# The place of a projection within its slot, on TensorE and on ScalarE

### What is the reference?

```python
q = (inputs @ Wq.T).reshape(b, l, H, DH)          # H = 16 heads, DH = 64
k = (inputs @ Wk.T).reshape(b, l, KV, DH)         # KV = 4
v = (inputs @ Wv.T).reshape(b, l, KV, DH)
q = _rms_norm(q, q_norm_w).transpose(0, 2, 1, 3)
k = _rms_norm(k, k_norm_w).transpose(0, 2, 1, 3)
...                                               # rotary embedding of q and k
scores = jnp.einsum('bhqd,bhkd->bhqk', q, k)
attn = jax.nn.softmax(scores.astype(jnp.float32), axis=-1).astype(q.dtype)
out = jnp.einsum('bhqk,bhkd->bhqd', attn, v)
out = out.transpose(0, 2, 1, 3).reshape(b, l, H * DH)
return out @ Wo.T
...
x = x + s * g            # g: silu of a mixture of experts on the same input
...                      # layer 1: windowed attention (16 heads of 8), an MLP,
                         # and an FFN with FP4 blocks as its gate
```

### What was edited?

On TensorE the projection of a slot moves from ahead of the slot's scores to behind the transposes, the sums, the product with V and the turning of the same slot. On ScalarE the wait for the projection and its two copies (the squares and V) move from ahead of the slot's exponential to right behind it, still ahead of the copy of the transposes. The list of bank uses is put in the same order, so some uses get another bank and another predecessor. VectorE's and GpSimd's programs, and all operations, stay as they are.

```diff
@@ Plan.__init__
         for n in range(SLOTS_A):
-            if n in self.proj:
-                uses.append(("proj", self.proj[n]))
             if main and n < UNITS and n % 2 == 0:
                 uses += [("scores", n), ("scores", n + 1)]
...
             if n in self.turn:
                 uses.append(("turned", self.turn[n]))
+            if n in self.proj:
+                uses.append(("proj", self.proj[n]))
@@ ScalarE, layer0
+                            u = n if plan.main else -LAG_O - 1
+                            if 0 <= u < UNITS:
+                                act.wait_ge(s.neg_max, u + 1)
+                                if u >= NP:
+                                    act.wait_ge(s.pt_psum, u - NP + 1)
+                                act.activation(PR[:, u % NP, :], PS[:, plan.bank("scores", u), :], ACT.Exp,
+                                               bias=NMX[:, u:u + 1], accum_out=SUM[:, u:u + 1]).then_inc(s.exp_done, 1)
                             if n in plan.proj:
...
                                 act.activation(VE[:, g % 2, p % NT, 0:DH], PS[:, bank, GH * DH:GW], ACT.Copy)\
                                     .then_inc(s.v_ready, 1)
-                            u = n if plan.main else -LAG_O - 1
-                            if 0 <= u < UNITS:
-                                act.wait_ge(s.neg_max, u + 1)
-                                if u >= NP:
-                                    act.wait_ge(s.pt_psum, u - NP + 1)
-                                act.activation(PR[:, u % NP, :], PS[:, plan.bank("scores", u), :], ACT.Exp,
-                                               bias=NMX[:, u:u + 1], accum_out=SUM[:, u:u + 1]).then_inc(s.exp_done, 1)
@@ TensorE, layer0
                         for n in range(SLOTS_A):
-                            if n in plan.proj:
-                                p = plan.proj[n]
-                                g, t = p // NT, p % NT
-                                if plan.ahead and n >= NEXT:
-                                    pe.wait_ge(s.xt_ready, 1)
-                                bank = take("proj", p)
-                                pe.matmul(PS[:, bank, 0:GW], XNT[:, t * P:(t + 1) * P], WQKV[:, g % KV, :],
-                                          start=True, stop=True).then_inc(s.proj_psum, 1)
...
                                 last.then_inc(s.turned_psum, 1)
+                            if n in plan.proj:
+                                p = plan.proj[n]
+                                g, t = p // NT, p % NT
+                                if plan.ahead and n >= NEXT:
+                                    pe.wait_ge(s.xt_ready, 1)
+                                bank = take("proj", p)
+                                pe.matmul(PS[:, bank, 0:GW], XNT[:, t * P:(t + 1) * P], WQKV[:, g % KV, :],
+                                          start=True, stop=True).then_inc(s.proj_psum, 1)
```

### Where does the old version spend its time?

The page is one execution under the profiler, slowest core; times in us unless marked ns, Lnnn a source line. Parts: engine busy times, 40 slices in busy tenths (PEclk is TensorE's granted clock), DMA queues, the critical chain, the costliest instruction groups (busy, mean ns, idle before and its releaser), DMA issues. The chain is left out here.

```text
span 4615.8 us, 94522 instructions
## 1 busy us (share of the span) xinstructions
PE 4000.8 (87%) x36073; PEld 2636.8 (57%) x36073; DVE 2704.9 (59%) x6367; ACT 2324.1 (50%) x5518; POOL 1272.6 (28%) x1743
## 2 busy tenths in 40 slices
PE   4889899888988989899888998989899888998976
PEld 2556565565655556565565665556565565665654
DVE  4556575565756656566565756656566565756543
ACT  2546455454555646455464555646455464554621
POOL 2232322223222232322323232232322323223110
PEclk9999999999999999999999999999999999999975
DMA  2000000000000000000000000000000000000000
GB/s 61 1 6 2 8 2 1 9 2 8 2 3 7 1 9 2 8 2 1 9 2 8 2 3 7 1 9 2 9 2 1 9 2 8 2 1 6 1 3 3
DMA packets 32382, 25.72 MB, mean 6 GB/s; under 512 B 4368, under 2 KB 30544, under 8 KB 31856
## 3 DMA queue, kind: packets, MB, share of 16 engines
q1 hardware_dynamic: 31856, 18.72, 1.4%
HBM read 14.52 MB, written 4.19 MB: 4 GB/s over the span
## 5 line engine op out<-in xcount | busy, mean ns | idle before, releaser
L555 ACT ACTIVATE ATT<-PS,NMX 128x512 f32<-128x512 f32 x1024 | 703.5, 687 | 1152.6 <-DVE NMX L753 1150.3
L753 DVE TENSOR_REDUCE NMX<-PS 128x1 f32<-128x512 f32 x1024 | 689.6, 684 | 745.5 <-PE PS L996 736.1
L996 PE MATMUL PS<-QKT 64*128 64x512 f32 x2048 | 612.9, 679 | 207.2 <-ACT ATT L555 116.2
L1004 PE MATMUL PS<-ID,ATT 128*128 128x128 f32 x4096 | 674.2, 289 | 104.8 <-ACT ATT L555 64.3
L1004 PEld LDWEIGHTS PS<-ID,ATT 128*128 128x128 f32 x4096 | 453.0, 144 | 423.7 <-issue 271.1
L1027 PE MATMUL PS<-ATT,VE 128*64 128x128 f32 x8192 | 579.5, 285 | 7.4 <-ACT ATT L562 5.8
L1027 PEld LDWEIGHTS PS<-ATT,VE 128*64 128x64 f32 x8192 | 453.9, 140 | 97.3 <-issue 84.1
L562 ACT ACTIVATE ATT<-PS 128x512 f32<-128x512 f32 x800 | 471.3, 591 | 56.7 <-PE PS L1004 52.4
L1138 PEld LDWEIGHTS PS<-KP,QP 32*64 32x64 f32 x8192 | 292.1, 138 | 317.9 <-ACT WATT L630 210.1
L485 POOL COPY RECB<-REC 128x512 f32<-128x512 f32 x128 | 78.4, 612 | 1243.0 <-DVE REC L758 1243.0
L1138 PE MATMUL PS<-KP,QP 32*64 32x64 f32 x8192 | 364.0, 230 | 60.0 <-ACT WATT L630 24.0
(11 more groups left out here) (196 smaller groups left out, 6404.4 us busy)
## 6 DMA issues: line engine op xcount, KB each, us to landing
X<-in_x SPq DMA_DIRECT2D x32, 256.0 KB, 2.9
out<-X1B SPq DMA_DIRECT2D x16, 256.0 KB, 2.2
WQKV<-in_wqkv SPq DMA_DIRECT2D x1, 768.0 KB, 4.7
WG<-in_wg_t SPq DMA_DIRECT2D x1, 576.0 KB, 6.0
WU<-in_wu_t SPq DMA_DIRECT2D x1, 576.0 KB, 7.1
WD<-in_wd_t SPq DMA_DIRECT2D x1, 576.0 KB, 7.1
WO<-in_wo_t SPq DMA_DIRECT2D x1, 512.0 KB, 5.3
W<-in_w SPq DMA_DIRECT2D x2, 256.0 KB, 3.7
```

What stands on the lines that cost most here:

```text
L555: act.activation(PR[:, u % NP, :], PS[:, plan.bank("scores", u), :], ACT.Exp, bias=NMX[:, u:u + 1], accum_out=SUM[:, u:u + 1]).then_inc(s. ...
L753: dv.tensor_reduce(NMX[:, u:u + 1], PS[:, plan.bank("scores", u), :], AX.X, ALU.max, negate=True).then_inc(s.neg_max, 1)
L996: pe.matmul(PS[:, banks[half], :], QKT[rows, g % 2, j % 2, t * P:(t + 1) * P], QKT[rows, g % 2, 2, :], start=True, stop=True).then_inc(s.s ...
L1004: last = pe.transpose(PS[:, bank, k * P:(k + 1) * P], PR[:, v % NP, k * P:(k + 1) * P], ID[:, :])
```

### How long did it take before?

| | before |
|---|---|
| median of three runs | 4609.9 us |
| the profiled execution, its own time | 4617.7 us |
| its span in the trace | 4615.8 us |
| TensorE matmul busy | 4000.8 us (87%) |
| VectorE busy | 2704.9 us (59%) |
| ScalarE busy | 2324.1 us (50%) |
| GpSimd busy | 1272.6 us (28%) |
| mean granted TensorE clock | 0.955 of full speed |
| L984, the projection | 228.2 us in 512 records, two for a tile |
| L555, the exponential on ScalarE | 703.5 us busy, 1152.6 us idle ahead of it, 1150.3 of that until VectorE's maximum (L753) |
| L753, the maximum on VectorE | 689.6 us busy, 745.5 us idle ahead of it, 736.1 of that until the scores (L996) |

### What was expected?

TensorE was taken as nearly full, with the loop scores, maximum, exponential, next scores close beside it. Per group 1.4 - 0.4 - 0.4 = 0.6 us more, in 48 groups about 28 us: 4637 us, range 4597 to 4675.

### Faster or slower?

Change in run time: +4.0%.

| | before | after |
|---|---|---|
| median of the timed runs | 4613.0 us | 4797.6 us (4787.7 to 4809.8, 4 runs) |
| ratio, 95% interval | | 1.0401 (1.0373 to 1.0429) |
| span of the profiled execution | 4615.8 us | 4807.9 us |
| TensorE matmul busy, for 36073 instructions in both | 4000.8 us | 4145.0 us |
| mean granted TensorE clock | 0.955 | 0.918 |

What follows compares the result with a forecast made beforehand.

Steps and rivals of the forecast that it cites:

- The loss in slot 6: Slot 6 of each group: later projection delays VectorE's reduction, then slot 7's maximum and turning; 1.4 us lost a group.
- The gain in the odd slots: Slots 3, 9 and 11: exponential goes ahead of the projection's copies; 0.4 us gained in slots 3 and 11, nothing in 9.
- The way to the other side: Odd slots: ScalarE's projection waits (171.0 us) are on the path; 1.0 us gained a group, 4562 us; chance of faster 0.22.

### Why was the prediction wrong?

The change made the kernel 4.0% slower (4797.6 against 4613.0 us); I forecast slower, but by 0.6%: 4637 us, with 4675 as the upper end.

**The main cause.** One pass computes the exponentials of one sequence in 64 slots, one in each, in four groups of 16; exponential n is that of slot n of a group, and groups 0, 1 and 2 have a projection in slots 3, 6, 9 and 11. In slot 6 the projection moved behind the scores, the transposes and the product with V. ScalarE and VectorE stood for it and its copies (1.56 and 2.14 us), and so TensorE got pauses of 1.14 and 0.48 us in slot 7 that it did not have. There the granted clock fell to its lower level: in groups 1 and 2 of 15 passes it fell between exponentials 5 and 12 in 24 of 30 groups, against 2 of 30 before. By the clock records the 24 falls began between 0.1 us before and 1.8 us behind exponential 7; the two before stood in slot 9. With slot 6 alone put back the kernel took 4601.1 us, with slot 6 alone moved 4804.4 us. With idle matmuls, whose result nothing reads, in the two pauses of groups 1 and 2, and nothing else changed, it took 4696.0 us, and the clock fell in none of the 30. So of the 196.5 us by which slot 6 makes the kernel slower, 101.6 are shown to be the clock. The other 95 are for the most part the waits. In group 0, where no idle matmuls were put and TensorE has one pause of 1.96 us, the clock was low for 3.4 us between exponentials 6 and 10 in 7 of 15 passes, and in none with slot 6 put back. So a part of the 95 is clock as well, up to some 20 us as an estimate from the mean granted clocks of the two kernels (0.948 and 0.951); how much is open.

**The step that failed: the clock had no term.** The prediction took durations at the full clock and counted waits only (1.4 us of loss less 0.8 us of gain in each of 48 groups), though it said that TensorE is nearly full and that a wait of an engine shows. It did not ask what a new pause does to the work behind it. In one pass that kept its clock the way from exponential 6 to 10 of group 1 took 16.41 us, in one that did not, 22.11 us, with busy time on TensorE up from 14.01 to 20.04 us for the same instructions. The trace before had such stretches to read, at the change from one pass to the next. Behind each span stand its length and TensorE's busy time, and third from the end the granted clock:

```profile
1650.00:1660.00 10.00, 7.09 (x34) 4.04 (x32) 3.01 (x6) 1.70 (x4) 4.43 (x6) 1.00 0.09 29
1660.00:1670.00 10.00, 4.98 (x13) 1.90 (x12) 3.02 (x11) 1.47 (x5) 1.13 (x2) 0.68 0.12 34
1670.00:1680.00 10.00, 8.24 (x34) 4.96 (x35) 8.62 (x23) 3.84 (x11) 6.33 (x10) 0.50 0.09 26
```

The Trainium skill, in "TensorE: Matmul & The Clock Gate", section "A second HAM failure mode: psum-queue depth-cycling", tells of a kernel in which TensorE stood still briefly between groups of matmuls, often enough for the clock to swing between its two levels. The traces agree: pauses of 1.14 and 0.48 us, with 1.3 us between them, came with the falls, and idle matmuls that left 0.35 and 0.26 us of them took the falls away.

**The loss in slot 6: right in its way and size.** The forecast was that the projection ends about where the product with V had ended, that the reduction of the squares begins 1.4 us later, and that the maximum of slot 7 and the turning wait with it. The trace shows each of these waits, and with a full clock slot 6 costs 1.5 us in group 1 (28.56 us from exponential 2 to 10, against 27.02 us with slot 6 put back). Over the run the forecast loss is 67 us (1.4 us in 48 groups), where at most the 95 us were measured. The Trainium skill, in "PSUM — Partial Sum Buffer", section "Engine vs sequencer instructions", says that the queues of ScalarE and VectorE are strictly first in, first out. The trace agrees: the maximum of slot 7 on VectorE started right behind the rotary products of the late tile (1010.16 us), and its scores had been there since slot 6 (they ended at 1005.28 us).

**The gain in the odd slots: too large.** I forecast 0.4 us each in slots 3 and 11 and nothing in slot 9, 0.8 us a group and 38 us in all. With slot 6 put back the three groups of a pass are shorter by 0.0, 0.4 and 0.5 us, and the run by 7 us (ratio 0.9986, 0.9973 to 1.0000). The clock took a part of this too: the mean granted clock of the executions is 0.957 before and 0.951 here, and in group 2 it was low for 3.4 us of slots 13 and 14 in the mean of 15 passes, where it was never low before. Group 1, at full clock in both, shows the gain without that: 0.4 us, half of the forecast. The exponential behind which the copies stand does come sooner, but it gives that back at the next one, which waits for VectorE's maximum: in slot 9 of group 1 exponential 9 came 1.35 us sooner behind 8, and exponential 10 1.33 us later behind 9. (The forecast's 0.6 us in 48 groups is 28.8 us, not 28, which changes nothing.)

**The way to the other side did not come.** The forecast's other case, 4562 us, took the 171.0 us that ScalarE waited for the projection as a cost on the path. With slot 6 put back ScalarE waited more, 258.7 us, and the kernel still took 4601.1 us: those waits lay off the path.

### What carries over to other kernels?

Where TensorE is nearly full, ask of every reordering not only how long someone waits but whether it puts a pause into TensorE's stream, and look at the granted clock behind it: here pauses of 1.6 us together were followed in 17 of 30 groups by a stretch 5.4 to 5.7 us longer. In this kernel the projection, which feeds two engines that run in program order, had to be early in slot 6, ahead of work that nobody waited for yet; in slots 3, 9 and 11 the same move was free (4601.1 against 4608.2 us), so a reordering is best tried one slot at a time. To tell a wait from its clock, fill the pause with matmuls that nobody reads: if the kernel gets faster, and the stretch is as long as one that kept its clock, that part was the clock.

### What did the runs show of the hardware?

- The fall is not certain for the same pauses. In groups 1 and 2 the changed kernel had the 1.14 us pause of slot 7 in all 30 groups and the 0.48 us pause in 28, and the clock fell in 24; where it stayed, exponential 6 to 10 took 16.4 us.
- The falls were not equally long. In 17 of the 24 the same way took 21.8 to 22.1 us, in six 19.4 to 19.5 us and in one 18.0 us.
- In a stretch in which the clock stood at 0.69 on average TensorE's busy time for the same 173 records rose by 43% (14.01 to 20.04 us), while the busy times of VectorE and ScalarE hardly moved (9.40 to 9.53 and 8.97 to 9.09 us). A matmul group of 1.13 us took 2.08 us there.
- Two groups of matmuls of 0.86 and 0.39 us, whose result nothing reads, put into these pauses, each 32 times in the run, made it 101.6 us faster (4797.6 to 4696.0 us).
